# Exponentials of an attention kernel taken two score banks at a time

## The chip, the cores and the metric

The kernel runs on one core of a Trainium2 chip. The metric is the device time of one execution, in microseconds. The kernel before took 5333.88 us (median of 3 runs, 5332.97 to 5335.14).

## The reference

The input `x` is 2 x 4096 x 256. Its rows are normalised, and three things are added: `x` itself, a 16-head attention over the normalised rows, and a feed-forward block over them. The feed-forward block is a chain of linear "butterfly" maps with one exact gelu in the middle. It plays no part here. Cut to the attention:

```python
qkv = (xn @ W_qkv + b_qkv).reshape(B, D, 3, H, p).transpose(2, 0, 3, 1, 4)   # H = 16 heads, p = 16
q, k, v = qkv[0], qkv[1], qkv[2]
scores = softmax(einsum('bhip,bhjp->bhij', q, k), axis=-1)                   # 4096 x 4096 per head and batch
out = einsum('bhij,bhjp->bhip', scores, v)
```

There is no scaling of the scores, so they are large, and each query's maximum over all 4096 keys has to be subtracted ahead of the exponential. Every one of 2 x 16 x 4096 x 4096 scores is exponentiated: 128 partitions x 512 columns, 8192 times.

## The kernel before, in words

A first block of code projects `x` to `q`, `k` and `v` and writes them to memory, with `q` and `k` as float16 high and low parts. The last block is the feed-forward part. Between them lies the attention, which takes from about 225 to 4960 us of the span.

The attention is cut into 64 "supers" (SUPER) of one batch, one head and 2048 queries (QB), and each super into 16 turns (UNITS), 1024 turns in all (UNITS_ALL). A turn treats one key tile of 128 keys out of each half of the 4096 keys, against all 2048 queries. Two kinds of work run side by side on TensorE in each turn `u`:

- The scores of turn u+1, `score(u + 1, r)` (line 1147), r = 0 to 7, called S0 to S7 here. Each is one matmul of 50 rows x 512 columns into one of four PSUM banks, `ps_s[:, r % 4, :]`. `SCORE` (line 584) orders them as two of the first key half, two of the second, two of the first, two of the second. ScalarE exponentiates each bank into `probs` (`exp`, line 879), called E0 to E7. S(r) waits until the exponential four before it, which read its bank, is done. Then `sums(u, half)` (line 1164) multiplies the exponentials of turn u with `v`: eight matmuls for each half. It needs E0, E1, E4, E5 of turn u for half 0 and the other four for half 1.
- The maxima for a query tile AHEAD (19) turns later. `piece(n, j)` (line 1122), j = 0 to 7, called P0 to P7, computes a float16 product of 128 queries with 512 keys, loaded from the float16 rows in `k_halves`. It goes into one of three banks, 4 to 6, taken in turn, so each piece takes the bank of the piece three before it. P3 (DIFFERENCE) is the product with the difference of two key chunks, one tile further on. ScalarE rectifies it into `spill` (`rectify`, line 896), called R here. The seven others are reduced to their maxima by VectorE (`reduce_piece`, line 945). P6 takes the bank that R empties, so P6 waits for R, and P7, P0 and the rest stand behind P6 in TensorE's order.

Each engine works through an order written out by hand. TensorE's in one turn (lines 1221 to 1242) is P0 S0 P1 S1 S2 P2 S3, sums of half 0, P3 P4 S4 S5 P5 S6 S7 P6 P7, sums of half 1. ScalarE's (lines 914 to 922) is E0 to E3, R, E4 to E7. VectorE's is the seven reductions, with small steps at each 16th turn: `negate`, `high_part`, `low_part` and `copy_rows` turn the finished maxima into rows (TensorE transposes them in `neg_to_rows`, ahead of P0), and `turn` (line 997) transposes the sums out of bank 7, for which the next super's first `sums` waits.

GpSimd expands `q` and `k` to float32 rows once a super and multiplies out the butterfly weights in the first eighth of the attention. SyncE loads the next heads. Both wait on the count of exponentials (`s_exp`) at multiples of 128.

Of the kernel before, what the change touches and what calls it, by code (L numbers as in the profile page):

```python
# [25 lines left out]
ACT = mybir.ActivationFunctionType  # L26
# [3 lines left out]
BANK = 512  # L30
# [23 lines left out]
def attention_and_butterfly_ffn(nc, x, w_qkv, b_qk_columns, b_v, w_exp, b_exp, up_planes, up_bias_columns, down_planes,  # L54
# [13 lines left out]
    QG = QB // BANK  # L68
# [33 lines left out]
    with ExitStack() as ctx:  # L102
        before_ffn = ctx.enter_context(ExitStack())

        def sb(name, shape, dt=F32, until=ctx):
            return until.enter_context(nc.sbuf_tensor(name, shape, dt))

        def sem(name):
            return ctx.enter_context(nc.semaphore(name))
# [439 lines left out]
        probs = sb("probs", [P, 4, QG * BANK], until=before_ffn)  # L549
# [25 lines left out]
        ps_s = psum[:, 0:4, :]  # L575
# [40 lines left out]
        def region(n):  # L616
            return psum[:, bank_of[n], :]

        def spilled(n):

            return PAIRS_OF_TILE * PAIRED + n - PAIRED + 1
# [14 lines left out]
        s_score = sem("scores_multiplied")  # L636
        s_exp = sem("exps_done")
# [36 lines left out]
        def ffn_loop(engine, step):  # L674


            for p in range(2):
                step(p, 0, p, p == 0)
            with engine.Fori(1, CHUNKS // 2) as i:
                for p in range(2):  # L680
                    step(2 * i + p, i, p, False)
# [14 lines left out]
        with nc.Block() as block:  # L696
            @block.gpsimd
            def _(pool):
# [41 lines left out]
                def load_planes(n):  # L740
                    _, _, src, s = turns[n]
                    flat = src[s].rearrange("a b k -> (a b k)")
                    pool.dma_start(planes[:, n % 2, :, :].rearrange("p a k -> p (a k)"), row(flat)).then_inc(s_plane[n % 2], 16)

                def fold_weights(k):

                    n, r = rows_of_turns[k // 6]
                    w, _, _, s = turns[n]
                    stride, down = 2 ** s, w is w_down_t
                    pair = w[:, :, :].rearrange("p r (n two s) -> p r n two s", two=2, s=stride)  # L750
# [126 lines left out]
            @block.scalar  # L877
            def _(act):
                def exp(u, r):
                    half, g = SCORE[r]  # L880
                    if g == 0 and u >= 2:
                        act.wait_ge(s_pv, 2 * (u - 2) + half + 1)
                    act.wait_ge(s_score, 2 * QG * u + r + 1)
                    nc.scalar.activation(probs[:, 2 * (u % 2) + half, BANK * g:BANK * g + BANK],  # L884
                                         ps_s[:, r % 4, :], ACT.Exp).then_inc(s_exp, 1)

                def rectify_pair(n, i):
                    nth = PAIRS_OF_TILE * n + i
                    act.wait_ge(s_diff_ps, nth + 1)
                    if nth >= QG:  # L890
                        act.wait_ge(s_region_free, vector_uses[use_of[(nth - QG) // PAIRS_OF_TILE, "second",
                                                                      (nth - QG) % PAIRS_OF_TILE]])
                    nc.scalar.activation(probs[:, 1, BANK * (nth % QG):BANK * (nth % QG) + BANK],
                                         region(use_of[n, "apart", i]), ACT.Relu).then_inc(s_spilled, 1)

                def rectify(n):
                    act.wait_ge(s_diff_ps, spilled(n))
                    if n >= PAIRED + 2:
                        act.wait_ge(s_region_free, vector_uses[use_of[n - 2, MERGED]])
                    nc.scalar.activation(spill[:, n % 2, :], region(use_of[n, DIFFERENCE]), ACT.Relu).then_inc(s_spilled, 1)  # L900

                for n in range(PAIRED):
                    for i in range(PAIRS_OF_TILE):
                        rectify_pair(n, i)
                for n in range(PAIRED, AHEAD):
                    rectify(n)
                act.wait_ge(s_ones_in, 16 * 4)
                act.wait_ge(s_region_free, vector_uses[use_of[PAIRED - 1, "second", PAIRS_OF_TILE - 1]])
                for r in range(QG):
                    exp(0, r)  # L910
                rectify(AHEAD)
                for r in range(QG, 2 * QG):
                    exp(0, r)
                for u in range(UNITS_ALL):
                    if u + 1 < UNITS_ALL:
                        for r in range(QG):
                            exp(u + 1, r)
                    if u + AHEAD + 1 < TILES_ALL:
                        rectify(u + AHEAD + 1)
                    if u + 1 < UNITS_ALL:  # L920
                        for r in range(QG, 2 * QG):
                            exp(u + 1, r)

                nc.scalar.activation(warm[0:1, 1:2], one[0:1, 0:1], ACT.Gelu)
                act.wait_ge(s_bias, 1)
                act.wait_ge(s_pv, 2 * UNITS_ALL)

                def step(c, i, p, first):
                    for m in range(HT):


                        act.wait_ge(s_h_ps, HT * c + m + 1)
                        if not first or m >= 2:
                            act.wait_ge(s_h_low, HT * c + m - 1)
                        nc.scalar.activation(gelus[:, m % 2, :], ps_h[:, m % 4, :], ACT.Gelu,  # L935
                                             bias=bias_up[:, 1, m:m + 1]).then_inc(s_h, 1)
                        act.wait_ge(s_h, HT * c + m + 1)
                        nc.scalar.copy(hidden_high[:, m, :], gelus[:, m % 2, :]).then_inc(s_h_high, 1)  # L938

                ffn_loop(act, step)  # L940
# [383 lines left out]
```

## Time and profile before

| | |
|---|---|
| median of 3 runs | 5333.88 us |
| profiled execution | 5331.87 us |
| its span | 5330.1 us |
| TensorE busy | 5278.1 us, 99% |
| ScalarE busy | 4953.3 us, 93% |
| VectorE busy | 4805.7 us, 90% |
| GpSimd busy | 1572.1 us, 29% |
| granted TensorE clock, mean | 0.994 |

The span is the profiled execution from its first instruction to its last, and 1.8 us of its time lie outside it. An engine counts as busy while any instruction of its own is in flight, and instructions of one engine overlap: a new one can start before the one ahead of it has written its last result. So a busy share near 100% doesn't say that an engine couldn't take more work. The distance between the starts of two instructions that wait for nothing says how much one costs.

### The profile page before, as it was taken

Reading aid. Unit: us, or ns where it says so; the run is one execution under the profiler, and the core shown is the slowest. Engines: PE = TensorE matmul, PEld = TensorE weight load, DVE = VectorE, ACT = ScalarE, POOL = GpSimd, SP = SyncE. Lnnn points to the kernel's source line nnn. Section 1 sums busy time; section 2 is a strip of 40 time slices with the busy share of each in tenths; the row PEclk is TensorE's granted clock in tenths of the full one; section 3 lists DMA queues with packets and bytes.
Section 4 is the critical chain, followed back from the end, with each engine's and each line's share of the span. In section 5 each row is a group of like instructions: output and inputs, shape, how many; then the busy total and the mean of one; then the engine's idle time right before and its main releaser. Section 6 shows DMA issues by size and latency. Waiting matters only on the chain.

```text
span 5330.1 us, 98874 instructions
## 1 busy us (share of the span) xinstructions
PE 5278.1 (99%) x36138; PEld 2262.5 (42%) x36138; DVE 4805.7 (90%) x9106; ACT 4953.3 (93%) x9745; POOL 1572.1 (29%) x677
## 2 busy tenths in 40 slices
PE   8999999999999999999999999999999999999999
PEld 7433333333333333333333333333333333333798
DVE  7899999999999999999999999999999999997333
ACT  6799999999999999999999999999999999999544
POOL 2668885122221222212222212221122221221000
PEclk9899999999999999999999999999999999999999
DMA  7410111000000000000000000000000000000111
GB/s 238 155 29 36 44 52 29 13 10 13 13 13 11 6 13 13 13 13 10 13 13 13 13 6 11 13 13 13 13 10 13 13 13 11 6 13 10 36 47 35
DMA packets 212355, 140.01 MB, mean 26 GB/s; under 512 B 149288, under 2 KB 189096, under 8 KB 209320
## 3 DMA queue, kind: packets, MB, share of 16 engines
q1 hardware_dynamic: 208432, 110.90, 8.0%
q0 software_dynamic: 3456, 23.07, 1.2%
q8 instruction: 270, 4.42, 0.3%
q14 instruction: 197, 1.61, 0.1%
HBM read 88.75 MB, written 42.99 MB: 25 GB/s over the span
## 4 chain that ended last, share of the span: by engine, by line
PE 45%; ACT 33%; DVE 11%; issue 7%; DVEq 0%; ACTq 0%
ACT probs L884 27%; PE psum L1174 16%; PE psum L1136 14%; PE psum L1160 8%; DVE maxima L957 7%; ACT spill L900 5%; PE psum L1277 3%; PE psum L1262 3%; DVE merged L953 2%; PE psum L1115 1%; DVE o_t L1001 1%; DVE neg_parts L982 0%; DVE neg_parts L986 0%; DVE neg_max L973 0%; DVE maxima L953 0%
## 5 line engine op out<-in xcount | busy, mean ns | idle before, releaser
L884 ACT ACTIVATE probs<-psum 128x512 f32<-128x512 f32 x8192 | 4268.3, 627 | 93.2 <-PE psum L1160 61.2
L957 DVE TENSOR_REDUCE maxima<-psum 128x1 f32<-128x512 f32 x6042 | 3871.7, 684 | 163.4 <-PE psum L1136 118.6
L1160 PE MATMUL psum<-q_rows,k_rows 50*128 50x512 f32 x8192 | 2337.5, 482 | 0.0
L1136 PE MATMUL psum<-k_halves,q_halves 48*128 48x512 f16 x7049 | 2199.4, 386 | 14.9 <-DVE maxima L957 5.0
L1174 PE MATMUL psum<-probs,v_cols 128*17 128x512 f32 x16384 | 2161.0, 599 | 3.7
L1160 PEld LDWEIGHTS psum<-q_rows,k_rows 50*128 50x128 f32 x8192 | 1300.5, 187 | 153.9 <-ACT probs L884 71.7
L1136 PEld LDWEIGHTS psum<-k_halves,q_halves 48*128 48x128 f16 x7049 | 530.0, 93 | 1404.8 <-DVE maxima L953 823.1
L785 POOL TENSOR_TENSOR o_t<-o_t,recip 128x256 f32<-128x256 f32 x64 | 39.7, 621 | 3208.2 <-DVE recip L1005 3208.2
L708 POOL TENSOR_SCALAR q_rows<-q_halves,unscales 48x2048 fp32r<-48x2048 f16 x128 | 696.4, 5441 | 12.1
L953 DVE CUSTOM_DVE_ANT_0 merged<-psum,spill 128x512 bf16<-128x512 f32 x1007 | 690.2, 685 | 9.4 <-PE psum L1136 7.1
L900 ACT ACTIVATE spill<-psum 128x512 f32<-128x512 f32 x1007 | 629.1, 625 | 11.9 <-PE psum L1136 6.4
L1174 PEld LDWEIGHTS psum<-probs,v_cols 128*17 128x17 f32 x16384 | 273.0, 95 | 498.7 <-issue 415.9
L1136 PEld LDWEIGHTS psum<-k_diff,q_halves 48*128 48x128 f16 x1007 | 93.2, 93 | 858.6 <-DVE maxima L957 801.2
L1136 PE MATMUL psum<-k_diff,q_halves 48*128 48x512 f16 x1007 | 390.2, 387 | 1.6 <-DVE maxima L966 1.0
L718 POOL TENSOR_SCALAR k_rows<-k_halves,unscales 48x2048 fp32r<-48x2048 f16 x64 | 348.2, 5440 | 24.4 <-POOLq L243 18.3
L935 ACT ACTIVATE gelus<-psum,bias_up 128x512 f32<-128x512 f32 x128 | 88.3, 689 | 181.4 <-PE psum L1262 176.2
L1075 DVE TENSOR_TENSOR hidden_low<-gelus,hidden_high 128x512 fp32r<-128x512 f32 x128 | 88.7, 693 | 102.3 <-ACT hidden_high L938 102.3
L1277 PE MATMUL psum<-k_halves,hidden_high 128*128 128x256 f32 x512 | 144.9, 283 | 0.0
L1277 PE MATMUL psum<-k_halves,hidden_low 128*128 128x256 f32 x512 | 144.9, 283 | 0.0
L1277 PE MATMUL psum<-k_rows,hidden_high 128*128 128x256 f32 x512 | 144.9, 283 | 0.0
L1081 DVE TENSOR_TENSOR y<-psum,y 128x1024 f32 (+1 forms) x16 | 19.6, 1225 | 125.0 <-PE psum L1277 125.0
L1262 PE MATMUL psum<-xn_high,q_rows 128*128 128x512 f32 x256 | 101.7, 397 | 0.0
(131 smaller groups left out, 2376.6 us busy)
## 6 DMA issues: line engine op xcount, KB each, us to landing
q_halves<-q_parts SPq DMA_DIRECT2D x384, 64.0 KB, 2.2
k_halves<-k_parts SPq DMA_DIRECT2D x192, 64.0 KB, 2.3
planes<-in_up_planes POOLq DMA_DIRECT2D x10, 1024.0 KB, 5.0
planes<-in_down_planes POOLq DMA_DIRECT2D x10, 1024.0 KB, 5.0
y<-in_x SPq DMA_DIRECT2D x16, 512.0 KB, 4.3
xn_transposed<-xnt SPq DMA_DIRECT2D x16, 512.0 KB, 5.2
q_parts<-parts SPq DMA_DIRECT2D x32, 256.0 KB, 5.7
k_parts<-parts SPq DMA_DIRECT2D x32, 256.0 KB, 2.9
```

The lines of the kernel that those rows point to most:

```text
L708: q_chain(nc.gpsimd.tensor_scalar(q_rows[m % 2][rows, :], q_halves[rows, m % 2, :], unscales[rows, head:head + 1], None, ALU.mult))
L718: k_chain(nc.gpsimd.tensor_scalar(k_rows[n % 2][rows, :], k_halves[rows, n % 2, :], unscales[rows, head:head + 1], None, ALU.mult))
L884: nc.scalar.activation(probs[:, 2 * (u % 2) + half, BANK * g:BANK * g + BANK], ps_s[:, r % 4, :], ACT.Exp).then_inc(s_exp, 1)
L900: nc.scalar.activation(spill[:, n % 2, :], region(use_of[n, DIFFERENCE]), ACT.Relu).then_inc(s_spilled, 1)
L953: nc.vector.tensor_tensor_reduce(merged[:, :], region(use), spill[:, n % 2, :], 1.0, LOWEST, ALU.add, ALU.max, accum_out=largest).then_inc ...
L957: nc.vector.tensor_reduce(largest, region(use), axis=AX_X, op=ALU.max).then_inc(s_region_free, 1)
L1075: nc.vector.tensor_tensor(hidden_low[:, m, :], gelus[:, m % 2, :], hidden_high[:, m, :].bitcast(F32), ALU.subtract).then_inc(s_h_low, 1)
L1136: nc.tensor.matmul(region(use_of[n, j]), q_halves[lower:lower + ROWS, m % 2, P * t:P * t + P], keys[lower:lower + ROWS, :], start=True, st ...
L1160: nc.tensor.matmul(ps_s[:, r % 4, :], k_rows[s // 2 % 2][lower:lower + ROWS + MAX_PARTS, key:key + P], q_rows[s % 2][lower:lower + ROWS + ...
L1174: last = nc.tensor.matmul(ps_o[VW * g:VW * g + SUMMED, :], v_cols[:, KT * (head % 2) + UNITS * half + at, 0:SUMMED], probs[:, 2 * (u % 2) ...
L1262: last = nc.tensor.matmul(ps_h[:, m % 4, :], w[:, k, P * m:P * m + P], x[:, KD * p + k, :], start=(n == 0), stop=(n == len(passes) - 1))
L1277: last = nc.tensor.matmul(ps_d[:, t, 0:D], h[:, m, P * t:P * t + P], w[:, m, :], start=(m == 0 and n == 0), stop=(m == HT - 1 and n == 2))
```

## The change

ScalarE takes two neighbouring banks in one instruction of 1024 columns: E0 and E1 become one instruction, and so do E2 and E3, E4 and E5, E6 and E7. It waits until both scores are there, and counts two exponentials at its end. Nothing else is touched. The loads of key pieces from float16 rows are as they were.

```diff
@@ exp(u, r)
-                    act.wait_ge(s_score, 2 * QG * u + r + 1)
-                    nc.scalar.activation(probs[:, 2 * (u % 2) + half, BANK * g:BANK * g + BANK],
-                                         ps_s[:, r % 4, :], ACT.Exp).then_inc(s_exp, 1)
+                    act.wait_ge(s_score, 2 * QG * u + r + 2)
+                    nc.scalar.activation(probs[:, 2 * (u % 2) + half, BANK * g:BANK * g + 2 * BANK],
+                                         ps_s[:, r % 4:r % 4 + 2, :].rearrange("p a n -> p (a n)"), ACT.Exp).then_inc(s_exp, 2)
@@ ScalarE's order, ahead of the loop and in it
-                for r in range(QG):
+                for r in range(0, QG, 2):
                     exp(0, r)
                 rectify(AHEAD)
-                for r in range(QG, 2 * QG):
+                for r in range(QG, 2 * QG, 2):
                     exp(0, r)
                 for u in range(UNITS_ALL):
                     if u + 1 < UNITS_ALL:
-                        for r in range(QG):
+                        for r in range(0, QG, 2):
                             exp(u + 1, r)
                     if u + AHEAD + 1 < TILES_ALL:
                         rectify(u + AHEAD + 1)
                     if u + 1 < UNITS_ALL:
-                        for r in range(QG, 2 * QG):
+                        for r in range(QG, 2 * QG, 2):
                             exp(u + 1, r)
```

## Rows read from the trace of the kernel before

**Rows 1.** The page's first part: busy time and share of each engine.

```profile
PE 5278.1 (99%) x36138; PEld 2262.5 (42%) x36138; DVE 4805.7 (90%) x9106; ACT 4953.3 (93%) x9745; POOL 1572.1 (29%) x677
```

**Rows 2.** One line's instructions, 1000 to 4800 us: duration min/median/max, first and last start.

```profile
L900 ACT ACTIVATE spill<-psum x826: 597/629/632, 1002.0 to 4799.8; 128x512 f32<-128x512 f32 x166
```

**Rows 3.** Chain of waits in order of time, 2505 to 2516 us: start, us, what.

```profile
2507.16 0.49 ACT spill L900
2507.65 1.91 ACT probs L884 x4
...
2512.22 0.45 PE psum L1136 x2
```

**Rows 4.** TensorE in order of time, 2507.6 to 2511.5 us: start, duration, instruction.

```profile
2507.71 0.39 PE L1136 MATMUL psum<-k_halves,q_halves 48*128 48x512 f16 x2
2508.03 1.05 PE L1174 MATMUL psum<-probs,v_cols 128*17 128x512 f32 x8
2509.01 0.39 PE L1136 MATMUL psum<-k_halves,q_halves 48*128 48x512 f16 x1
2509.02 0.50 PE L1160 MATMUL psum<-q_rows,k_rows 50*128 50x512 f32 x1
...
2509.27 0.58 PE L1160 MATMUL psum<-q_rows,k_rows 50*128 50x512 f32 x2
...
2510.09 1.05 PE L1174 MATMUL psum<-probs,v_cols 128*17 128x512 f32 x8
...
2511.08 0.39 PE L1136 MATMUL psum<-k_halves,q_halves 48*128 48x512 f16 x1
```

**Rows 5.** ScalarE in order of time, from four short windows around 2502 to 2512 us.

```profile
2502.45 0.63 ACT L900 ACTIVATE spill<-psum 128x512 f32<-128x512 f32 x1
2507.02 0.63 ACT L900 ACTIVATE spill<-psum 128x512 f32<-128x512 f32 x1
2509.61 2.07 ACT L884 ACTIVATE probs<-psum 128x512 f32<-128x512 f32 x4
2511.53 0.63 ACT L900 ACTIVATE spill<-psum 128x512 f32<-128x512 f32 x1
```

**Rows 6.** VectorE in order of time, 2507.6 to 2514.2 us.

```profile
2508.24 0.69 DVE L953 CUSTOM_DVE_ANT_0 merged<-psum,spill 128x512 bf16<-128x512 f32 x1
...
2508.86 2.48 DVE L957 TENSOR_REDUCE maxima<-psum 128x1 f32<-128x512 f32 x4
2511.54 1.36 DVE L957 TENSOR_REDUCE maxima<-psum 128x1 f32<-128x512 f32 x2 [0.20 <-PE psum L1136]
2512.82 0.68 DVE L953 CUSTOM_DVE_ANT_0 merged<-psum,spill 128x512 bf16<-128x512 f32 x1
```

**Rows 7.** Waits, 1000 to 4000 us: who waited for whom, us in total, times, longest.

```profile
PEld psum L1136 <- ACT spill L900: 187.4, 612, 0.3
...
ACT probs L884 <- PE psum L1160: 25.2, 63, 0.4
```

**Rows 8.** ScalarE's groups by shape: count | busy us, mean ns | idle before.

```profile
L893 ACT ACTIVATE probs<-psum 128x512 f32<-128x512 f32 x68 | 36.5, 597 | 8.5 <-PE psum L1115 5.9
...
L380 ACT CAST diff_parts<-k_kept 128x512 f16<-128x512 f32 x4 | 2.4, 613 | 0.5 <-DVE k_kept L480 0.5
L372 ACT ACTIVATE k_minus<-k_halves 48x1024 f16<-48x1024 f16 x2 | 2.1, 1051 | 0.0
...
L348 ACT ACTIVATE powers<-lengths 128x32 f32<-128x32 f32 x1 | 0.2, 230 | 6.0 <-DVE lengths L431 6.0
```

**Rows 9.** ScalarE in order of time, 2515 to 2530 us.

```profile
2528.13 2.11 ACT L884 ACTIVATE probs<-psum 128x512 f32<-128x512 f32 x4 [0.35 <-PE psum L1160]
```

**Rows 10.** The same line as in Rows 2, 300 to 900 us.

```profile
L900 ACT ACTIVATE spill<-psum x127: 597/629/632, 300.7 to 895.6; 128x512 f32<-128x512 f32 x127
```

**Rows 11.** The page's costliest groups: count | busy us, mean ns | idle before.

```profile
L1160 PEld LDWEIGHTS psum<-q_rows,k_rows 50*128 50x128 f32 x8192 | 1300.5, 187 | 153.9 <-ACT probs L884 71.7
```

## The prediction

> **What bounds the kernel now.** I read the busy shares first. TensorE stands at 99%, ScalarE at 93%, VectorE at 90% [rows 1], which tempts one to name an engine. But the shares count overlapping instructions, so I went on to spacings. From the middle of the trace one R (the rectified difference piece, one in each turn) begins (4799.8 - 1002.0) / 825 = 4.603 us after the other on average [rows 2]. An ordinary turn takes 4.51 us (2507.02 to 2511.53) or 4.57 us (2502.45 to 2507.02) [rows 5].
>
> The chain of waits then shows ScalarE's real pace. Four exponentials with nothing to wait for take 1.91 us, one R takes 0.49 us [rows 3]. Nine such instructions at 0.48 to 0.49 are 4.3 to 4.4 us, less than the turn. So ScalarE does wait in each turn, though the waits view gives it only 25.2 us in 3000 us [rows 7]: the wait lies between E7's start and E0's, under E7's own duration. What it waits for is a closed loop, which the timelines of TensorE and ScalarE give with all its links, from R's end to the next R's end [rows 4, 5]:
> - R ends at 2507.02 + 0.63 = 2507.65, and P6, which needs R's bank, starts at 2507.71: 0.06.
> - P6 to the sums of half 1 at 2508.03: 0.32. These sums hold TensorE until P0 and S0 at 2509.01: 0.98.
> - S0 ends at 2509.52 and E0 starts at 2509.61: 0.60 from P0.
> - E0 to E3 take 2.07, to 2511.68. R, next in ScalarE's order, ends at 2511.53 + 0.63 = 2512.16: 0.48.
>
> The sum, 4.51 minus what rounding takes, is the turn. The waits view agrees on its weak side: TensorE's P6 waited for R in 612 of 652 turns (3000 / 4.603), 187.4 us [rows 7].
>
> VectorE is near. Its turn from 2508.24 to 2512.82 is 4.58 with a wait of 0.20 in it, so it could do 4.38 [rows 6].
>
> **The change, part by part.**
>
> *Fixed cost saved.* No exponential of 1024 columns is in the trace. The nearest rows are a 512-column cast of 613 ns and a 1024-column copy of 1051 ns on ScalarE, so 512 more columns cost 438 ns [rows 8]. A lone 512-column activation out of PSUM takes 597 ns [rows 8], and one behind another adds (2.07 - 0.597) / 3 = 0.491 [rows 5]. A pair then takes 0.597 + 0.438 = 1.035 alone and 0.491 + 0.438 = 0.929 behind another. Each merge saves 0.05, four a turn 0.21, two of them inside the loop 0.11: E01 and E23 take 1.96 where E0 to E3 took 2.07. The bounds: at worst no saving (a pair costs two); at best 0.10 a merge, if a column costs what lies between an activation of 32 columns, 230 ns, and one of 512, 597 ns [rows 8]: 0.765 ns, 0.39 us for 512. I take the value of the row with 1024 columns, which is nearest.
>
> On this price the Trainium skill has figures of its own. "ScalarE: Activation LUTs", section "What ACT_TABLE_LOAD costs", gives an ACTIVATE with immediate operands 186 ns plus 0.833 ns a column, and says that neighbours overlap by some 93 ns. By that a merge would save 93 ns, and a pair alone would take 1.04 us. The trace agrees with the length and not with the saving: neighbours follow at 0.48 to 0.49 us, not 0.52. With the page's saving the loop's gain would be 0.19 in place of 0.11, and the whole would come out 80 us lower.
>
> *The later start.* E01 has to wait for S1 as well as S0. S1 goes to the same rows of the array as S0. S1 and S2 are one row, start 2509.27, 0.58 long, and its end, 2509.85, is S1's [rows 4]. With the 0.09 that lay between S0's end and E0's start, E01 starts at 2509.94, not 2509.61: 0.33 later. Bounds: as low as 0.25, the distance between the starts of S0 and S1 (2509.02, 2509.27), if ends that are modelled are late; as high as 0.4, if S1 slips behind P1. I take 0.33. Nothing hides it. Behind the waiting E01 stand E23, R and E45 on ScalarE; R holds P6, and behind P6 stands all of TensorE.
>
> *The loop afterwards* is 4.51 + 0.33 - 0.11 = 4.73 us (4.735 before rounding). E23 needs S3, long done by then. The pair's double count of `s_exp` at its end frees S0's bank later by one exponential. S0 and S1 need E45, which ends 0.93 after R, and they start only 1.36 after it: covered. S2 needs E67, which ends 1.86 after R, against a start of S2 at about 1.7: it slips by 0.15 to 0.2. S2, P2, S3 and the sums of half 0 move with it. P3, and with it R, has more slack than that (P3 ends some 0.6 ahead of R's new start), and S5 ends about 0.1 ahead of what E45 needs. S6 and S7 wait for E23's end, 0.49 ahead of R's; P6 waits for R anyway. The waits of the sums, and those of GpSimd and SyncE at multiples of 128, keep their meaning.
>
> *VectorE* gets slack: 4.38 of work in 4.73. The four turns of each super that are longer today (a super of 16 is 73.65 us, 1.0 more than eight of 4.51 and eight of 4.57) are mostly VectorE catching up after its transpose, and this slack covers that. What stays is the insertion of the transposed maxima ahead of P0, inside the loop: 0.35 a super, as the exponentials' wait shows [rows 9], 0.022 a turn. While GpSimd is busy with weights the turn is (895.6 - 300.7) / 126 = 4.721, 0.118 over the average [rows 10]. Over some 150 turns that is 17 us, of which I let the new slack take 6.
>
> *The sum.* 4.735 + 0.022 - 4.603 = +0.154 us a turn. Of the 1024 turns about 1004 have the R loop; the last ones have neither pieces nor R, and I give them nothing. 1004 x 0.154 = +155, less 6: +149. The profiled execution's own 5331.9 (span 5330.1 and 1.8 around it) becomes 5481. The median of the runs lies 2.0 above that execution, so 5483.
>
> **The rivals.**
>
> *ScalarE is the bound (faster).* Then the merge pays in full: 0.21 a turn, which VectorE's 0.20 of slack just lets through. 1004 x 0.20 = -201: 5133. For it: 93% busy, and it heads the chain. Against: the distance between E7's start and E0's, and P6's wait for R. The skill's figure would ask for 0.37 a turn, and VectorE's floor would cap it at the same 5133.
>
> *S1 is ready earlier.* With the delay at 0.25 the loop is 4.655, 0.074 over today's average: +74 - 6, so 5402.
>
> *S2's wait becomes a second loop.* A loop over two turns: P7 to the sums 0.32, to P0 0.98, to E01's start 0.93, E01 and E23 1.96, R 0.49, E45 and E67 1.86, to S2 0.05, to the sums of half 0 about 0.69, to P4 0.99 [rows 4], to its reduction 0.46, that reduction 0.69, to P7 0.06 [rows 4, 6]. The sum is 9.48, or 4.74 a turn, a tie with the first loop. It decides as soon as S2 pays for its weight load of 0.187 [rows 11] after the wait: 9.67 / 2 = 4.83, +0.10 more, +100: 5583.
>
> *No change.* With the delay at 0.25 and the saving at its best, 0.20 in the loop, the loop is 4.56. With the turns at a head's change at 4.58 to 4.62 on average, that is 5310 to 5350, around today's time. It needs two bounds at once.
>
> **How the numbers follow.** The forecast has 0.61, with a range of its own of 5440 to 5530. The second loop has 0.15, the earlier S1 0.12, ScalarE as the bound 0.08, no change 0.04. The range of 5400 to 5560 takes in the earlier S1 and the near half of the second loop. It leaves out the two cases at or below today's time and the far half: about 0.19. A difference of 0.2%, 11 us, is what a measurement of this kernel can tell from none. Faster is 0.08, same 0.04, slower 0.88. That the change doesn't do what it says is small: only the instruction's width and its two counts are in the diff, and its phrase about float16 rows names what the kernel does already.
>
> **What would show it.** In the new trace: 4096 exponentials of 1024 columns, about 1.03 us after a wait, 0.93 apart otherwise; R from start to start 4.73 in nearly all turns, without the alternation of 4.51 and 4.57; E01's start 0.9 behind P0's; P6 always waiting for R; a plain gap on ScalarE of some 0.4 ahead of E01 (4.735 less 1.96, 0.49 and 1.86), as S1's wait; VectorE's busy share down with the longer turn. An R spacing of 4.4 would show ScalarE as the bound, one of 4.8 with S2 always starting just after E67's end the second loop. If E01 starts less than 0.85 after P0, the delay is mis-sized.

## The result, and the profile after

The changed kernel takes 5495.2 us (median of 4 runs, 5493.6 to 5496.5), the kernel before 5333.9: 3.0% longer, ratio 1.030 with a 95% interval of 1.028 to 1.032. The forecast was 5483, in a range of 5400 to 5560. The profiled execution took 5495.7 us, its span 5494.0.

The first part of the page after answers to [rows 1]. After it come the engines' shares of the chain that ended last, and the exponentials' group:

```profile
PE 5444.3 (99%) x36138; PEld 2331.4 (42%) x36138; DVE 4872.8 (89%) x9106; ACT 4689.6 (85%) x5649; POOL 1570.9 (29%) x677
...
PE 87%; DVE 9%; issue 1%; ACT 0%; ACTq 0%
...
L884 ACT ACTIVATE probs<-psum 128x1024 f32<-128x1024 f32 x4096 | 3990.4, 1035 | 526.0 <-PE psum L1160 522.6
```

ScalarE has 4096 instructions fewer and 264 us less of busy time, and now sits idle for 522.6 us ahead of its exponentials, waiting for a score (61 us before). It has left the chain. R's spacing, against [rows 2]:

```profile
L900 ACT ACTIVATE spill<-psum x797: 597/606/608, 1002.1 to 4795.6; 128x512 f32<-128x512 f32 x200
```

(4795.6 - 1002.1) / 796 = 4.766 us a turn, where it was 4.603. From the first of the 1007 R to the last it is 4803.1 us, where it was 4648.5: 155 of the 164 us between the two profiled executions. The waits between 1000 and 4000 us, against [rows 7]:

```profile
ACT probs L884 <- PE psum L1160: 311.2, 630, 1.2
...
PEld psum L1136 <- ACT spill L900: 1.4, 5, 0.3
```

The first line is the wait ahead of E01 (E0 and E1 in one instruction; so E23, E45, E67), 0.49 us a time. The second was not forecast: by it TensorE hardly ever waits for R any more (5 times, where it was 612). One turn of the kernel after shows what lies behind it. ScalarE in order of time, 2509.7 to 2514.9 us, and then TensorE in the same stretch (start, duration), against [rows 4, 5]:

```profile
2509.07 1.06 ACT L884 ACTIVATE probs<-psum 128x1024 f32<-128x1024 f32 x1
2510.59 1.94 ACT L884 ACTIVATE probs<-psum 128x1024 f32<-128x1024 f32 x2 [0.47 <-PE psum L1160]
2512.42 0.61 ACT L900 ACTIVATE spill<-psum 128x512 f32<-128x512 f32 x1
```

```profile
2509.74 0.39 PE L1136 MATMUL psum<-k_halves,q_halves 48*128 48x512 f16 x1
...
2510.08 0.60 PE L1160 MATMUL psum<-q_rows,k_rows 50*128 50x512 f32 x2
...
2510.84 1.05 PE L1174 MATMUL psum<-probs,v_cols 128*17 128x512 f32 x8
2511.82 0.39 PE L1136 MATMUL psum<-k_diff,q_halves 48*128 48x512 f16 x1
...
2512.58 0.73 PE L1160 MATMUL psum<-q_rows,k_rows 50*128 50x512 f32 x2
2513.08 0.47 PE L1136 MATMUL psum<-k_halves,q_halves 48*128 48x512 f16 x2
2513.48 1.05 PE L1174 MATMUL psum<-probs,v_cols 128*17 128x512 f32 x8
2514.46 0.39 PE L1136 MATMUL psum<-k_halves,q_halves 48*128 48x512 f16 x1
```

P0 starts at 2509.74 and E01 at 2510.59: 0.85. E01 and E23 take 1.94, to 2512.53. S6 and S7 (the row of two at 2512.58) start 0.05 and 0.39 after that, P6 and P7 (the row of two) at 2513.08 and 2513.16, the sums at 2513.48, the next P0 at 2514.46.

R ends at 2512.42 + 0.61 = 2513.03, and the first of the two pieces starts 0.05 later, as in the kernel before. So TensorE still comes up against R's end, and the 5 in the waits view doesn't say otherwise. But the second piece starts another 0.08 later, where in [rows 4] the two started together. The second is P6. The trace keeps with each weight load the semaphore that it waits for, and the load that waits for R's count is the second of the two in 741 of 797 turns between 1000 and 4800 us; in the kernel before it was the first in all 825. By these records P7, which uses the rows of the other key half, goes ahead as soon as R has ended, and P6 starts 0.24 after S7, which is on its rows.

From E23's end to the sums are 0.95: 0.05 to S6, 0.34 to S7, 0.24 to P6, 0.32 to the sums. The same stretch by way of R would be 0.49 + 0.06 + 0.32 = 0.87. So the turn of the kernel after is 0.85 + 1.94 + 0.95 + 0.98 = 4.72.

### The profile page after: what moved, and what is told of

Same layout as the page of the kernel before. It is cut to its first block, busy times and chain, and to the rows that moved or that the text cites. A ratio compares the mean times of both kernels' runs of the same rounds, so it can differ in the third digit from the quotient of the medians.

```text
span 5494.0 us, 96830 instructions
## 1 busy us (share of the span) xinstructions
PE 5444.3 (99%) x36138; PEld 2331.4 (42%) x36138; DVE 4872.8 (89%) x9106; ACT 4689.6 (85%) x5649; POOL 1570.9 (29%) x677
## 4 chain that ended last, share of the span: by engine, by line
PE 87%; DVE 9%; issue 1%; ACT 0%; ACTq 0%
PE psum L1174 33%; PE psum L1160 25%; PE psum L1136 21%; DVE maxima L957 6%; PE psum L1277 3%; PE psum L1262 3%; DVE merged L953 2%; PE psum L1115 1%; ACT probs L884 0%; DVE neg_parts L982 0%; DVE neg_max L973 0%; DVE neg_parts L986 0%; DVE o_t L1001 0%; PE psum L1193 0%; PE psum L1200 0%
## 5 line engine op out<-in xcount | busy, mean ns | idle before, releaser
L884 ACT ACTIVATE probs<-psum 128x1024 f32<-128x1024 f32 x4096 | 3990.4, 1035 | 526.0 <-PE psum L1160 522.6
L1160 PE MATMUL psum<-q_rows,k_rows 50*128 50x512 f32 x8192 | 2685.3, 457 | 5.3 <-ACT probs L884 5.1
L1136 PE MATMUL psum<-k_halves,q_halves 48*128 48x512 f16 x7049 | 2240.8, 386 | 7.5 <-DVE maxima L953 1.9
L1160 PEld LDWEIGHTS psum<-q_rows,k_rows 50*128 50x128 f32 x8192 | 1328.1, 187 | 220.3 <-ACT probs L884 71.0
L1136 PEld LDWEIGHTS psum<-k_halves,q_halves 48*128 48x128 f16 x7049 | 564.5, 93 | 1357.0 <-DVE maxima L953 826.0
L900 ACT ACTIVATE spill<-psum 128x512 f32<-128x512 f32 x1007 | 610.0, 606 | 5.1 <-PE psum L1136 5.1
```

The source lines that it names most:

```text
L1136: nc.tensor.matmul(region(use_of[n, j]), q_halves[lower:lower + ROWS, m % 2, P * t:P * t + P], keys[lower:lower + ROWS, :], start=True, st ...
L1160: nc.tensor.matmul(ps_s[:, r % 4, :], k_rows[s // 2 % 2][lower:lower + ROWS + MAX_PARTS, key:key + P], q_rows[s % 2][lower:lower + ROWS + ...
```

## The experiments

**Where does the turn close?** First theory: E0's start waits for S1, and the loop runs E01, E23, R, P6, sums, P0. Second: E23 frees its two banks only at its end, S6 and S7 wait for that, and P6 stands behind them. A third would be that the wide instruction is dear in itself.

Two scores awaited, eight single instructions:

```diff
-                    act.wait_ge(s_score, 2 * QG * u + r + 1)
+                    act.wait_ge(s_score, 2 * QG * u + r + (1 if r % 2 else 2))
```

> Eight instructions of 512 columns as before, but each even one (E0, E2, E4, E6) waits for both scores of its pair. First theory (the later start of E0 lies in the loop E0 to E3, R, P6, P7, sums, P0): E0 starts some 0.86 after P0 as in the changed kernel, not 0.59, so the turn is 4.51 + 0.27 = 4.78, and the whole 5334 + 1004 x 0.2 = some 5550, above the changed kernel, which has the merges' saving. Second theory (a pair frees its two banks only at its end, and S6 waiting for E23 is what closes the turn): banks are freed one by one here, so no loss, 5334 to 5350. Third (the wide instruction itself is dear): 5334.

Measured: 5515.4 us (ratio 1.034, 1.033 to 1.036), 35 below the first theory's number and far from the second's and third's. The wait alone, with nothing merged, costs more than the whole change. Its ScalarE, and its P0:

```profile
2507.72 2.07 ACT L884 ACTIVATE probs<-psum 128x512 f32<-128x512 f32 x4 [0.23 <-PE psum L1160]
```

```profile
2506.89 0.39 PE L1136 MATMUL psum<-k_halves,q_halves 48*128 48x512 f16 x1
```

P0 starts at 2506.89, so E0 starts 0.83 after it, against 0.60 before. E2, E4 and E6 wait for a second score here too; the first pair by itself follows below.

The first pair apart, the other three merged (kernel after as the base):

```diff
-                    act.wait_ge(s_score, 2 * QG * u + r + 2)
...
+                    w = 2 if r in (2, 4, 6) else 1
+                    act.wait_ge(s_score, 2 * QG * u + r + w)
...
+                    if w == 1 and r % 2 == 0:
+                        exp(u, r + 1)
```

> The changed kernel, with E0 and E1 apart and only E23, E45 and E67 merged. First theory: E0 starts 0.59 after P0 again, E0 + E1 + E23 take 0.60 + 0.49 + 0.92 = 2.01 against 2.07 before, so the loop is 4.45; other loops of TensorE and VectorE stand at 4.4 to 4.5, so 5280 to 5335, and the whole loss is gone though three of four merges stay. Second theory: S6 still waits for a whole E23, but that ends 0.2 earlier, so 5334 or so too: this run alone doesn't tell them apart. Third (wide instructions cost more): three quarters of the loss stay, some 5455.

Measured: 5365.9 us (1.006, 1.005 to 1.008). Four fifths of the loss are gone, not all of it: 31 us over the upper end of the first theory. What holds this kernel comes at the end of this section.

Only the first pair merged (the lines taken out are those of the run above):

```diff
-                    w = 2 if r in (2, 4, 6) else 1
+                    w = 2 if r in (0,) else 1
```

> The kernel before with E0 and E1 merged and nothing else: E2 to E7 are single. First theory: E01 starts 0.86 after P0, then 1.02, 0.49, 0.49 and R 0.49: the loop is 4.51 + 0.27 - 0.06 or 4.72 to 4.78, so 5490 to 5550: one merge of four brings all of the loss. Second theory: S6 needs E2 alone, 0.49 before E3's end, and S7 E3: the turn falls below that of the changed kernel by 0.1 or more, under 5400. Third: a quarter of the loss, some 5375.

Measured: 5469.9 us (1.026, 1.024 to 1.028): less than the first theory's 5490, well over the second's 5400. One merge of four brings 138 of the 161 us. But it is 25 us faster than all four, so the other three add something. In this kernel P6 waits for R, and starts 0.05 after its end:

```profile
PEld psum L1139 <- ACT spill L903: 193.1, 632, 0.3
```

R shortened to a quarter in the changed kernel, which leaves three quarters of the difference piece out. VectorE reads the quarter four times over:

```diff
-                    nc.scalar.activation(spill[:, n % 2, :], region(use_of[n, DIFFERENCE]), ACT.Relu).then_inc(s_spilled, 1)
+                    nc.scalar.activation(spill[:, n % 2, 0:P], region(use_of[n, DIFFERENCE])[:, 0:P], ACT.Relu).then_inc(s_spilled, 1)
...
```

> The changed kernel with R rectifying 128 of its 512 columns; VectorE reads these four times over, so its work is as long as before. The maxima are then not those of the reference. R gets some 0.32 shorter, and the banks of the scores are freed when they were. First theory (the loop goes through R's end and P6): the turn falls from 4.72 by up to 0.32, to the next loop at 4.4 to 4.55: 5180 to 5330. Second theory (E23's end lets S6 go, and S7, P6 and P7 stand behind S6): E23's end doesn't move against P0, the turn stays at 4.70 to 4.72 and the time at 5480 to 5495.

Measured: 5491.4 us (1.030, 1.028 to 1.032), the second theory's number. R went from 606 to 285 ns, and R's spacing stayed:

```profile
L900 ACT ACTIVATE spill<-psum x798: 277/285/286, 1000.2 to 4797.3; 128x128 f32<-128x128 f32 x200
```

(4797.3 - 1000.2) / 797 = 4.764. R's end doesn't close the turn of the changed kernel. TensorE's S6 and S7, P6 and P7 in this run:

```profile
2510.35 0.73 PE L1160 MATMUL psum<-q_rows,k_rows 50*128 50x512 f32 x2
...
2510.71 0.60 PE L1136 MATMUL psum<-k_halves,q_halves 48*128 48x512 f16 x2
```

R ended at 2510.47, and TensorE no longer waits for it. The first piece starts at 2510.71, and the second at 2510.71 + 0.60 - 0.39 = 2510.92, again 0.24 after S7; it is P6 in 729 of 798 turns. With the run of the first pair: the late start of E01 is the cost, and E23, S6, S7 and P6 are the way by which it comes round.

S4 to S7 alternate between the key halves, so that S6 and S7 sit in different rows of the array. E45 and E67 then each write the same 512 queries of both halves of `probs`:

```diff
-        SCORE = [(r // 2 % 2, 2 * (r // 4) + r % 2) for r in range(2 * QG)]
+        SCORE = [(0, 0), (0, 1), (1, 0), (1, 1), (0, 2), (1, 2), (0, 3), (1, 3)]
```

> The changed kernel, with only S4 to S7 alternating between the key halves, so that S6 and S7 use different rows of the array; S0 to S3 and E01 as in the change. Revised theory (E23's end, S6, S7, P7, sums is the link that closes the turn, 0.95 long, 0.33 of it S7 behind S6): the link falls below R's, and R's loop, 0.06 + 0.32 + 0.99 + 0.86 + 1.02 + 0.91 + 0.49 = 4.65, takes over: 0.07 less a turn than the changed kernel, some 5425, with P6 now waiting for R. Rival (R, or something else of E01's start alone, closed it): no change, 5485 to 5500.

Measured: 5430.6 us (1.019, 1.017 to 1.020), against 5425. The waits show R's end back in its place, 1000 to 4000 us:

```profile
PEld psum L1143 <- ACT spill L907: 181.8, 598, 0.3
```

P6's weight load starts 0.05 after R's end in the median turn, as in the kernel before; in the changed kernel it is 0.13. So S7 behind S6 on the same rows was worth 65 us, and below it stands R's loop, as worked out, though not alone: in 450 of 807 turns P7 starts last, behind VectorE's reduction in its bank.

**Can both costs be taken away?** All pairs across the halves (E01 then waits for the older sums of both halves as well):

```diff
+        SCORE = [(r % 2, r // 2) for r in range(2 * QG)]
...
+                    nc.scalar.activation(probs[:, 2 * (u % 2):2 * (u % 2) + 2, BANK * g:BANK * g + BANK],
+                                         ps_s[:, r % 4:r % 4 + 2, :], ACT.Exp).then_inc(s_exp, 2)
```

> The changed kernel, but scores alternate between the key halves (S0 first half, S1 second half, and so on), so a pair's two scores sit in different rows of the array and don't queue behind each other; one instruction writes the same 512 queries of both halves. Revised theory (the loop is E23's end, S6, S7, P7, sums, P0, S0, S1, E01, E23, and both S0 to S1 and S6 to S7 cost 0.25 to 0.33 because they share rows): E01 starts 0.6 to 0.7 after P0, S7 follows S6 by under 0.15, and the turn falls from 4.72 to about 4.45, where R's loop (0.06 + 0.32 + 0.98 + 0.65 + 1.94 + 0.49 = 4.44) and VectorE (4.38) stand: 5180 to 5260, faster than the kernel before. If instead it is the pairing as such (two banks filled and freed together) whatever rows the scores use: 5450 to 5500.

Measured: 5504.6 us (1.033, 1.031 to 1.035), a clear miss. E01 starts later, not earlier:

```profile
2509.49 0.39 PE L1136 MATMUL psum<-k_halves,q_halves 48*128 48x512 f16 x1
...
2510.44 1.02 ACT L884 ACTIVATE probs<-psum 128x1024 f32<-128x1024 f32 x1 [0.48 <-PE psum L1160]
```

It is 0.95 from P0: S1 has left S0's rows for those of P0 and P1, and stands behind both. With S1 issued ahead of P1:

```diff
-                    piece(n, 1)
                     score(u + 1, 1)
+                    piece(n, 1)
```

> As the run before, with S1 issued ahead of P1 in place of behind it. If P1 delays S1 (both now use the second rows), E01 starts another 0.1 to 0.2 earlier and the turn falls with it unless another loop stands there: 5150 to 5250, and not slower than the run before by over 20.

Measured: 5365.1 us (1.007, 1.005 to 1.008). E01 starts 0.73 after P0 (2509.09 and 2509.82), and 139 us come back, but the kernel is still slower than before, 115 over the upper end of what I expected. P1 now comes later, behind S1, and P7 starts last, behind VectorE, in 758 of 820 turns.

```profile
2509.82 1.02 ACT L884 ACTIVATE probs<-psum 128x1024 f32<-128x1024 f32 x1 [0.39 <-PE psum L1160]
```

The alternating order alone, on the kernel before with its single exponentials, as a control:

```diff
-        SCORE = [(r // 2 % 2, 2 * (r // 4) + r % 2) for r in range(2 * QG)]
+        SCORE = [(r % 2, r // 2) for r in range(2 * QG)]
```

> The kernel before (eight single exponentials) with the alternating order of scores and nothing else, as a control. Its loop has no pair in it and E0 starts after S0 as ever, so the R loop of 4.51 stays: 5310 to 5350. If it gets as fast as the merged one, the gain there is the order's and not the pairs'.

Measured: 5329.6 us (1.000, 0.999 to 1.001). The order alone does nothing.

The changed kernel, pairs in one half, with the same move of `score(u + 1, 1)` ahead of `piece(n, 1)`:

> The changed kernel with S1 issued ahead of P1, pairs in one key half as in the change. If S1's lateness is that it shares rows with S0, nothing is gained: E01 still 0.8 to 0.86 after P0, 5480 to 5510. If it is P1 ahead of S1 that delays it, 0.1 to 0.2 a turn comes back: 5300 to 5400.

Measured: 5484.5 us (1.029, 1.027 to 1.031). E01 still starts 0.85 after P0 in the median turn. There P1 is not what holds S1 up: it is S0, on its rows.

Both scores ahead of P0, pairs across the halves:

```diff
-                    piece(n, 0)
                     score(u + 1, 0)
-                    piece(n, 1)
                     score(u + 1, 1)
+                    piece(n, 0)
+                    piece(n, 1)
```

> All pairs across key halves, and TensorE's order S0 S1 P0 P1 S2 in place of P0 S0 P1 S1 S2. E01 starts some 0.61 after the sums give TensorE free, not 0.73, so R's loop is 4.42. But P0 stands behind S1 on the same rows and comes 0.33 later to VectorE: by the loop of P0, P1, P2, P4 and their reductions a turn of 4.5 to 4.6. So 5270 to 5400, under the 5365 of the run with S1 early only if VectorE's 0.2 of slack covers P0's delay.

Measured: 5388.3 us (1.010, 1.009 to 1.012), not under the 5365. VectorE waits longer for pieces over the same 3000 us, where the run with S1 early had 124.0 us of it, so its slack doesn't cover P0's delay:

```profile
DVE maxima L957 <- PE psum L1136: 177.1, 558, 0.3
```

P7 starts 0.13 after P6 there, right after the reduction that frees its bank, in 802 of 815 turns last.

**Do the pairs outside the loop cost?** Only E45 and E67 merged (against the run with the first pair apart):

```diff
-                    w = 2 if r in (2, 4, 6) else 1
+                    w = 2 if r in (4, 6) else 1
```

> The kernel before with E4, E5 and E6, E7 merged, E0 to E3 single. Neither pair lies in the loop of 4.51, S6 and S7 are freed singly: no change, 5325 to 5345. If S2 waiting for a whole E67 costs, the turn grows by what S2 slips, up to 0.2: 5400 and more.

Measured: 5387.1 us (1.010, 1.009 to 1.012), neither number, and nearer to the one that says S2's wait costs. TensorE, ScalarE and VectorE of one turn and the start of the next:

```profile
2511.68 0.39 PE L1139 MATMUL psum<-k_halves,q_halves 48*128 48x512 f16 x1
...
2512.02 0.60 PE L1163 MATMUL psum<-q_rows,k_rows 50*128 50x512 f32 x2
...
2512.46 0.39 PE L1163 MATMUL psum<-q_rows,k_rows 50*128 50x512 f32 x1
2512.78 1.05 PE L1177 MATMUL psum<-probs,v_cols 128*17 128x512 f32 x8
```

```profile
2510.14 1.94 ACT L885 ACTIVATE probs<-psum 128x1024 f32<-128x1024 f32 x2
```

```profile
2509.64 1.36 DVE L960 TENSOR_REDUCE maxima<-psum 128x1 f32<-128x512 f32 x2 [0.23 <-PE psum L1139]
```

E67 ends at 2512.08. S2, which needs all of it, can't start before, and S3 follows on the same rows at 2512.46. The sums of half 0 start 1.10 after P0 (2511.68, 2512.78), where [rows 4] have 1.08. Over the turns between 1000 and 4800 us the mean goes from 1.07 to 1.13, as much as R's spacing grows (4.603 to 4.656). From there the delay goes on to P4, to VectorE's wait for it (0.23), and by the bank of P4 to P7, which holds the sums again. This is the third way round the turn. P7 starts after P6 here, within 0.07 of that reduction's end, in 728 of 816 turns, and in the run with the first pair apart in 754 of 820.

Finally S4 to S7 across the halves, with E0 and E1 apart (against the run with S4 to S7 across):

```diff
-                    if r in ():
+                    if r in (0,):
                         for q in (r, r + 1):
                             act.wait_ge(s_score, 2 * QG * u + q + 1)
                             nc.scalar.activation(probs[:, 2 * (u % 2) + half, BANK * q:BANK * q + BANK],
                                                  ps_s[:, q % 4, :], ACT.Exp).then_inc(s_exp, 1)
                         return
```

> As the run before, with E0 and E1 apart as well. Both costs are then gone by the revised theory: R's loop is 0.06 + 0.32 + 0.99 + 0.59 + 0.60 + 0.49 + 0.91 + 0.49 = 4.45, VectorE's work 4.38; 0.0 to 0.1 a turn below the kernel before, 5240 to 5330. If waits of S2 for a whole E67 and of S6 for a whole E23 cost something of their own, it stays above 5340, near the 5366 of the run with the first pair apart.

Measured: 5341.8 us (1.0019, 1.0010 to 1.0028), between the two numbers expected. This is the merged kernel with all the known costs but S2's wait taken out, and it has three merges of four. It doesn't beat the kernel before. The trace shows what holds it, on TensorE and on VectorE:

```profile
2510.93 0.51 PE L1143 MATMUL psum<-k_halves,q_halves 48*128 48x512 f16 x2
```

```profile
2510.30 1.29 DVE L964 TENSOR_REDUCE maxima<-psum 128x1 f32<-128x512 f32 x2 [0.20 <-PE psum L1143]
```

P6 starts at 2510.93 and P7 at 2510.93 + 0.51 - 0.39 = 2511.05. The first of the two reductions, P4's at 0.69 us, ends at 2510.99 and frees the bank that P7 takes. P7 starts last, behind VectorE in this way, in 817 of 824 turns. So the loop that closes this kernel's turn doesn't pass R: P7 to the sums 0.32, to P0 0.98, to the sums of half 0 1.07, to P4 0.99, to its reduction 0.46, that reduction 0.69, to P7 0.05, in sum 4.56 (the median turn has 4.57). The expectations took VectorE's 4.38 of work for the floor and left this out. S2's wait for E67 lies in the 1.07. A quarter of the turns of the kernel before have 1.01 or less there, and with that the sum would be 4.50. No run separates the two. The loop was there before the change too: P7 came last in 462 of 825 turns, at 4.57 in the median, and the two pieces started together after R in 358, at 4.51.

## Why the prediction was right, and where it was not

*An engine's busy share was no bound.* Right. ScalarE lost 264 us of work, and the kernel became slower by 161.

*The later start of E01.* The mechanism was right, the term too large: 0.33 a turn was forecast, 0.85 against 0.59 (medians) is 0.26. The mistake lies in one row of before, S1 and S2 with one start and one end [rows 4]. I took its end for S1's. In the kernel after the same row ends at 2510.68, when E01 has been running since 2510.59, so that end is S2's. The bound of 0.25 was nearly the value, but by luck. In the kernel after S1 starts 0.34 after S0, and S1, S3, S5 and S7, each behind another score on its rows, are 0.39 long. Of the two in the row before it is the second that starts 0.34 after S0 and is 0.39 long (2509.35 to 2509.75). So the start at 2509.27, from which the bound was taken, was S2's as well.

*The saving.* E01 and E23 take 1.94 against the forecast 1.96 and the 2.07 before; the slope between the two rows of other instructions [rows 8] held to 0.02. By the figure of the Trainium skill ("ScalarE: Activation LUTs", "What ACT_TABLE_LOAD costs") the two merges in the loop would save 0.19; 0.13 were measured, so the runs decide against it.

*The loop afterwards.* The sum, 4.73, matched (4.72 in most turns), but from other links. The failed step is "S6 and S7 wait for E23's end, 0.49 ahead of R's; P6 waits for R anyway". R's own loop is 4.51 + 0.26 - 0.13, about 4.65. P6 did wait for R, but it also stands behind S7 on its rows, and that ends later. What closes the turn is E23's end, S6, S7 and P6 behind one another on the same rows, and the sums: 0.95 from E23's end, against 0.87 by way of R. The short R left the time where it was, and S6 and S7 on different rows took off the 65 us down to R's loop. The two errors, 0.07 too much at S1 and 0.08 too little here, cancelled. The right total was partly luck.

*S2's wait for E67, "covered".* Wrong when it stands alone: with only the last pairs merged it cost 55 us. In the changed kernel no run shows it; it should lie under the longer loop. The rival built on it was right in its place, not in its price: it took S2 to pay a weight load of 0.19 more, and put the kernel at 5583.

*What is left of the sum.* Forecast 4.757 a turn on average, measured 4.766. The turns at a head's change added more than I gave them: (4.766 - 4.72) x 16 = 0.7 a super, not 0.35. VectorE's slack didn't take in what happens there, its transpose among it. The stretch after the last R grew from 456.5 to 465.0 us, where I had given nothing. No run took either apart.

## What to carry to other kernels

Where a turn is closed by a loop of semaphores, a merge is worth what it takes off the loop's links, less what it adds at both of its ends: the start moves from the first input's arrival to the last's, and the release from the first half's to the second's. Here these cost 0.26 and 0.08 a turn against 0.13 saved. Look too for other loops next to the one that is to be shortened: here one through TensorE and VectorE already closed more than half of the turns. Before merging, look at whether both inputs really arrive together (here they queue on the same rows of the array), and follow what is queued behind each buffer released late. A start-to-start distance that is longer than the engine's pace says that the engine isn't the bound, whatever its busy share.

## What the runs showed of the hardware that was not expected

Two scores of 50 rows in the same rows of the array follow each other by 0.33 to 0.34 us, and two in different rows can start within 0.01 us. In the run with S6 and S7 across the halves both are one row of 0.49 us, in the changed kernel one of 0.73:

```profile
2510.30 0.49 PE L1167 MATMUL psum<-q_rows,k_rows 50*128 50x512 f32 x2
```

And a float16 product on the same rows ahead of a score holds it up too: moving S1 from behind P1 to ahead of it brought E01 from 0.95 to 0.73 after P0.

A piece behind a score on its rows starts 0.24 us after it (P6 behind S7, P5 behind S5), and a piece issued later can start first when its own rows are free: by the semaphores of their weight loads P7 started 0.08 us ahead of P6 in 741 of 797 turns of the changed kernel. So TensorE's order, as it is written out in the program, isn't always the order in which the profile shows its matmuls to start.
